# A selective-scan layer on eight cores: first B evacuation moved to VectorE, the first output chunk over eight slots, x_in's silu waiting per block, LayerNorm sums ahead of the silus

### What is the reference?

```python
xn = layernorm(x)                               # x: (16, 2048, 1024)
x_and_res = xn @ in_proj_w.T + in_proj_b        # 2 x 1024 wide
x_in, res = silu(x_and_res[..., :1024]), x_and_res[..., 1024:]
ssm = x_in @ x_proj_w.T + x_proj_b              # delta (16), B (1024), C (1024)
delta = clip(softplus(ssm[..., :16] @ dt_proj_w.T + dt_proj_b), 1e-5, 0.1)
# along the sequence, for each channel and each of 16 states:
h = clip(h * clip(exp(A * delta), 1e-6, 1) + B * delta * x_in, -100, 100)
y = sum(h, over states) * C + D_param * x_in
out = x + (y * silu(res)) @ out_proj_w.T + out_proj_b + ffn(xn)   # ffn: a 1024 x 1024 matrix from small factors
```

### Which lines change?

Four edits. The schedule of the first output chunk is the one of the others (one block in each of slots 8 to 15), for which the store of the feed-forward matrix moves ahead of the loads of weights in slot 7, and the casts of the last two blocks of the output weights from slot 7 to slot 6. Slot 0's B is evacuated by VectorE, with a semaphore of its own; ScalarE evacuates the small delta projection ahead of chunk 1's LayerNorm factors, after loading the exponential's table with a dummy activation, and of chunk 1's four applies on VectorE two stand behind the first scan. x_in's silu of block m waits for yb of block m two chunks back, where block 0 waited for all eight. In the slots of `var_at` the sums stand ahead of the silus.

```diff
--- before.py
+++ after.py
@@ -52,10 +52,9 @@
                 st_at[f + t] += [(c, t)]
                 ap_at[f + NTT + t] += [(c, t)]
             var_at[f + NTT - 1] = c
-        first = ((), (0,), (1,), (2,), (3,), (4,), (5,), (6, 7))
         last = ((), (0,), (1,), (2, 3), (4, 5), (6,), (7,))
         others = tuple((m,) for m in range(DCH))
-        for q, ms in enumerate(first if c == 1 else last if c == NCH - 1 else others):
+        for q, ms in enumerate(last if c == NCH - 1 else others):
             out_at[b + DCH + q] += [(c - 1, m) for m in ms]
     for i in range(8):
         wf_at[4 + i // 2] += [(0, i)]
@@ -168,7 +167,7 @@
         pe_T, pe_w, pe_f, pe_y = sem("pe_T"), sem("pe_w"), sem("pe_f"), sem("pe_y")
         act_xT, act_w, act_f = sem("act_xT"), sem("act_w"), sem("act_f")
         v_win, v_ap, v_xT, v_fin = sem("v_win"), sem("v_ap"), sem("v_xT"), sem("v_fin")
-        v_bn, v_mv = sem("v_bn"), sem("v_mv")
+        v_bn, v_mv, v_B0 = sem("v_bn"), sem("v_mv"), sem("v_B0")
         act_x, act_dl, act_e, act_ln = sem("act_x"), sem("act_dl"), sem("act_e"), sem("act_ln")
         act_B, act_C, act_R, act_o = sem("act_B"), sem("act_C"), sem("act_R"), sem("act_o")
         act_da, act_st, act_rl, act_rs = sem("act_da"), sem("act_st"), sem("act_rl"), sem("act_rs")
@@ -316,6 +315,12 @@
                     sy.dma_start(
                         out=bass.AP(u[p], SEG + 2, [[GW, 128], [SEG, GRP - 1], [1, TC]]),
                         in_=bass.AP(u[p], 2, [[GW, 128], [0, GRP - 1], [1, TC]])).then_inc(d_u[p], 16)
+                if s == 7:
+                    sy.wait_ge(act_w, 16)
+                    for i in range(2):
+                        sy.dma_start(
+                            out=bass.AP(wos_d, i * 4 * 128 * 2 * D + D, [[2 * D, 128], [128 * 2 * D, 4], [1, D]]),
+                            in_=bass.AP(wf16[i], 0, [[DCH * TC, 128], [D, 4], [1, D]])).then_inc(d_wff, 16)
                 for (c, m) in out_at[s + 1]:
                     load_wo(c, m)
                 if s < NOUT:
@@ -334,12 +339,6 @@
                     for i in range(2):
                         sy.dma_start(out=ft(g2[i], 0, D)[0:64, :],
                                      in_=g2_d.ap()[:, i * D:(i + 1) * D]).then_inc(d_g, 16)
-                if s == 7:
-                    sy.wait_ge(act_w, 16)
-                    for i in range(2):
-                        sy.dma_start(
-                            out=bass.AP(wos_d, i * 4 * 128 * 2 * D + D, [[2 * D, 128], [128 * 2 * D, 4], [1, D]]),
-                            in_=bass.AP(wf16[i], 0, [[DCH * TC, 128], [D, 4], [1, D]])).then_inc(d_wff, 16)
 
                 if s == NSL - 11:
                     sy.wait_ge(d_wos, 16 * DCH)
@@ -408,7 +407,7 @@
                     gp.wait_ge(d_u[(s + 1) % 2], 16 * ((s + 1) // 2))
                     if s + 2 < DCH:
                         load_weights(s + 2)
-                    for m in ((), (), (0,), (1,), (2,), (3,), (4, 5), (6, 7))[s]:
+                    for m in ((), (), (0,), (1,), (2,), (3,), (4, 5, 6, 7), ())[s]:
                         cast_wo(m)
             for (c, m) in out_at[NSL - 1]:
                 accumulate(c, m)
@@ -471,8 +470,10 @@
                     te.wait_ge(v_win, 11)
                 else:
                     te.wait_ge(d_wx[kk], 16)
-                if s >= 1:
-                    te.wait_ge(act_B, s)
+                if s == 1:
+                    te.wait_ge(v_B0, 1)
+                elif s >= 2:
+                    te.wait_ge(act_B, s - 1)
                 for k in range(DCH):
                     mm = te.matmul(pB[:, :], w_x[kk][:, k * 128:(k + 1) * 128],
                                    seg(xin[c % 2], k), start=(k == 0), stop=(k == DCH - 1))
@@ -557,7 +558,7 @@
                     elif m == 1:
                         te.wait_ge(act_ln, NSL)
                     elif m == 2:
-                        te.wait_ge(act_B, NSL)
+                        te.wait_ge(act_B, NSL - 1)
                     elif m == 4:
                         te.wait_ge(act_C, NSL)
                     elif m == 5:
@@ -735,8 +736,7 @@
             ln_nmr(1)
             v.wait_ge(v_nmr, 3)
             v.wait_ge(pe_T, NTT)
-            for t in range(3):
-                ln_apply(1, t)
+            ln_apply(1, 0)
 
             def clip_carry(s, n0):
 
@@ -769,6 +769,8 @@
                 if 0 <= s - 1 and keeps(s - 1):
                     clip_carry(s - 1, 8)
                 if s == 0:
+                    ln_apply(1, 2)
+                    ln_apply(1, 3)
                     evac_xT(1, 0)
                     evac_xT(1, 1)
                 z, w = s - 1, s + 1
@@ -797,9 +799,15 @@
                     if c == 1 and k == 0:
                         v.wait_ge(d_wff, 32)
                     v.tensor_mul(seg(yb[c % 2], k), pS[z % 2][:, :], rs[z % 2][:, :]).then_inc(v_y, 1)
+                if w == 0:
+                    v.wait_ge(pe_B, 1)
+                    v.tensor_scalar(Bf[0][:, :], pB[:, :], cc(C_BB), None, op0=ALU.add).then_inc(v_B0, 1)
                 if w < NSL:
                     v.wait_ge(v_t1, w + 1)
-                    v.wait_ge(act_B, w + 1)
+                    if w:
+                        v.wait_ge(act_B, w)
+                    else:
+                        v.wait_ge(v_B0, 1)
                     if w >= 2:
                         v.tensor_mul(u[w % 2][:, 2:SEG], Bf[w % 2][:, :], t1[w % 2]).then_inc(v_u, 1)
                     else:
@@ -807,7 +815,7 @@
                                      Bf[w][:, :].unsqueeze(1).broadcast_to([128, 4, TC]),
                                      t1[w].unsqueeze(1).broadcast_to([128, 4, TC])).then_inc(v_u, 1)
                 if s == -1:
-                    ln_apply(1, 3)
+                    ln_apply(1, 1)
                 if s in var_at:
                     ln_var(var_at[s])
                 if s - 1 in var_at:
@@ -873,9 +881,9 @@
 
             def silu_x(c, m):
                 sc.wait_ge(pe_x, c * DCH + m + 1)
-                if c >= 2 and m == 0:
+                if c >= 2:
                     sc.wait_ge(pe_C, (c - 1) * DCH)
-                    sc.wait_ge(v_y, (c - 1) * DCH)
+                    sc.wait_ge(v_y, (c - 2) * DCH + m + 1)
                 sc.activation(seg(xin[c % 2], m), bank(("x", c, m))[:, :], AF.Silu,
                               bias=cc(C_BIN + m)).then_inc(act_x, 1)
 
@@ -919,7 +927,7 @@
                     sc.wait_ge(v_win, 8)
                     sc.wait_ge(v_ac, 2)
                     sc.wait_ge(v_ini, 7)
-                if n0 % 8 == 0:
+                if n0 % 8 == 0 and (s or n0):
                     if s >= 1:
                         sc.wait_ge(v_scan, scans(s - 1, n0 + 8))
                     lead(s, n0)
@@ -929,8 +937,12 @@
 
             for m in range(DCH):
                 silu_x(0, m)
+            sc.activation(msq[:, 1:2], eps_c[:, :], AF.Exp)
+            sc.wait_ge(v_win, 8)
+            sc.wait_ge(v_ini, 7)
+            lead(0, 0)
+            dl_evac(0)
             ln_rstd(1)
-            dl_evac(0)
             def steps_B(w):
                 sc.wait_ge(pe_dt, w + 1)
                 sc.activation(pDT[:, :], pDT[:, :], AF.Exp, bias=cc(C_BDT + w % DCH)).then_inc(act_e, 1)
@@ -938,6 +950,8 @@
                 if w >= 2:
                     sc.wait_ge(v_t1, w - 1)
                 sc.activation(dl[w % 2][:, :], pDT[:, :], AF.Ln, bias=1.0).then_inc(act_ln, 1)
+                if w == 0:
+                    return
                 sc.wait_ge(pe_B, w + 1)
                 if w >= 2:
                     sc.wait_ge(v_u, w - 1)
@@ -1023,8 +1037,11 @@
                 evac_pre(pre_at[s - 1][-2:])
                 if s % DCH == 6 and s // DCH + 1 < NCH:
                     dl_evac(s // DCH + 1)
+                if s in var_at:
+                    sums_x(s)
                 silus(s)
-                sums_x(s)
+                if s not in var_at:
+                    sums_x(s)
                 if s + 1 < NSL:
                     da_exp(s + 1, 0, 8)
                 if s in var_at:
```

### What did one profiled run look like?

How to read it: one execution, slowest core, us unless ns; L and a number is a source line. 1 busy time by engine, 2 the same in 40 slices (tenths; PEclk the granted TensorE clock), 3 DMA queues, 4 the chain that set the end, 5 groups by cost and what they waited for, 6 DMA issues and landing times.

```text
span 1363.6 us, 16197 instructions; the slowest of 8 cores (1356.6 to 1363.6 us)
## 1 busy us (share of the span) xinstructions
PE 1164.1 (85%) x4392; PEld 458.4 (34%) x4392; DVE 1323.4 (97%) x699; ACT 1193.0 (87%) x1900; POOL 72.2 (5%) x101
## 2 busy tenths in 40 slices
PE   5686977899898878889978899879989787998986
PEld 3232432333233333333333333323323333333332
DVE  5899999999989999999999999999999999999997
ACT  3899899999889998899989999899988888888872
POOL 1001000000000000000000000000000000011000
PEclk9777777878788897787788887888878999787879
DMA  9548667557665355444545435534544435456432
GB/s 282 96 94 148 132 120 201 116 104 150 137 128 147 103 136 146 121 120 136 145 118 139 135 101 155 151 85 139 139 118 111 116 87 152 106 118 160 120 93 70
DMA packets 126248, 176.44 MB, mean 129 GB/s; under 512 B 31232, under 2 KB 87104, under 8 KB 126160
## 3 DMA queue, kind: packets, MB, share of 16 engines
q1 hardware_dynamic: 112480, 150.49, 38.2%
q0 software_dynamic: 13680, 24.91, 14.3%
HBM read 101.45 MB, written 35.65 MB: 101 GB/s over the span
## 4 chain that ended last, share of the span: by engine, by line
DVE 29%; issue 25%; PE 22%; ACT 14%; DMA 7%; SPq 1%; DVEq 1%; ACTq 0%
DVE h L762 24%; PE pS L511 8%; ACT da L927 8%; DMA u<-u 5%; PE pB L477 3%; PE pC L487 2%; DVE pS L779 2%; DMA xin<-x 1%; PE pO L525 1%; PE pO L522 1%; ACT L927 1%; ACT xtile L836 1%; PE pR L497 1%; PE pX L445 1%; PE pX L525 1%
## 5 line engine op out<-in xcount | busy, mean ns | idle before, releaser
L762 DVE TENSOR_TENSOR_SCAN h<-da,u 128x4112 f16<-128x4112 f16 (+1 forms) x134 | 1110.7, 8328 | 10.4 <-ACT da L927 9.7
L927 ACT ACTIVATE da<-dl,consb 128x512 f16<-128x512 f16 x1024 | 640.2, 709 | 0.8
L511 PE MATMUL pS<-h,eye 128*128 128x512 f16 x1024 | 318.6, 466 | 167.6 <-DVE h L762 166.2
L511 PEld LDWEIGHTS pS<-h,eye 128*128 128x128 f16 x1024 | 107.3, 111 | 361.6 <-issue 343.7
L477 PE MATMUL pB<-xin,wx 128*128 128x512 f16 x512 | 148.9, 444 | 0.4 <-ACT Bf L944 0.4
L497 PE MATMUL pR<-xnT,win 128*128 128x512 f16 x512 | 145.7, 437 | 0.0
L487 PE MATMUL pC<-xin,wx 128*128 128x512 f16 x512 | 138.9, 421 | 0.0
L375 POOL DMA_DIRECT2D yt<-ost x56 | 47.9, 866 | 1053.5 <-ACT ost L982 979.9
L958 ACT ACT_TABLE_LOAD x64 | 82.1, 1283 | 18.1 <-PE pR L497 16.9
L445 PE MATMUL pX<-xnT,win 128*128 128x512 f16 x328 | 87.5, 415 | 3.2 <-DMA xnT<-xn 1.9
L497 PEld LDWEIGHTS pR<-xnT,win 128*128 128x128 f16 x512 | 56.2, 110 | 80.9 <-issue 67.8
(11 more groups left out here) (145 smaller groups left out, 948.6 us busy)
## 6 DMA issues: line engine op xcount, KB each, us to landing
u<-u SPq DMA_DIRECT2D x62, 896.0 KB, 5.3
wo<-wos SPq DMA_DIRECT2D x56, 512.0 KB, 6.2
xtile<-x SPq DMA_DIRECT2D x48, 512.0 KB, 6.2
yt<-xt SPq DMA_DIRECT2D x56, 256.0 KB, 6.9
yt<-ost POOLq DMA_DIRECT2D x56, 256.0 KB, 4.3
wx<-w_x POOLq DMA_DIRECT2D x15, 256.0 KB, 6.9
xnT<-x SPq DMA_DIRECT2D x4, 512.0 KB, 7.1
da<-w_in SPq DMA_DIRECT2D x4, 512.0 KB, 11.4
```

Of the source, the lines that this page charges most:

```text
L511: mm = te.matmul(pS[s % 2][:, :], eye[:, :], h[:, n * SEG + 2:(n + 1) * SEG], start=(n == 0), stop=(n == NST - 1))
L762: v.tensor_tensor_scan(h[:, n0 * SEG:n1 * SEG], da[:, n0 * SEG:n1 * SEG], u[p][:, 0:(n1 - n0) * SEG], 0.0, op0=ALU.mult, op1=ALU.add).then ...
L927: sc.activation(da[:, n * SEG + 2:(n + 1) * SEG], dl[s % 2][:, :], AF.Exp, scale=cc(C_AL + k * NST + n)).then_inc(act_da, 1)
```

### What were the times without the change?

| What | Value |
|---|---|
| median of 3 runs | 1363.91 us (1363.37 to 1364.22) |
| the profiled execution's own time | 1365.09 us |
| its span on the slowest core (core 0) | 1363.6 us |
| spans of the 8 cores | 1356.6 to 1363.6 us |
| VectorE (DVE) busy | 1323.4 us (97%) |
| ScalarE (ACT) busy | 1193.0 us (87%) |
| TensorE (PE) busy | 1164.1 us (85%) |
| scans on VectorE (L762), 134 of them | 1110.7 us |
| x_in's silu on ScalarE waiting for yb of VectorE | 15.5 us, 5 times, longest 3.5 us |

### What was predicted before the run?

The prediction took VectorE, busy 97% of the span, to bound the kernel. Head 3.5, slot 3 2.2 and chunk starts 7 sum to 12.7 us off 1363.9, so 1351.5 us, range 1347 to 1357.

### What happened to the run time?

The edit hardly moved the run time (-0.34%).

The changed kernel takes 1359.22 us (median of 6, 1356.88 to 1360.36), the kernel before 1363.72 us in the runs beside it (median of 6): ratio 0.9966, 95% interval 0.9953 to 0.9978. That is 4.5 us off, where 12.7 us were forecast. The profiled execution took 1359.16 us; its slowest core is now core 3 with a span of 1357.6 us, and the others lie between 1349.6 and 1356.8 us.

A forecast was written before the change was run, and what follows sets the result against it.

The forecast's parts named there:

- the 0.8 us that had been counted as a gain in the same place: Slot 9 to 10: a gain of 0.8 us, in one of the forecast's three lines of chunk starts.
- the spread of the first output chunk: Before slot 17's first scan: the 4.20 us stop, one slot after two output blocks in one slot, goes.
- the head: Start of the kernel: first scan some 5 us earlier, two applies (1.54 us) moved behind it, about 3.5 us stay.
- chunk starts: VectorE's waits for the exponentials at chunk starts, 9.7 us in seven stops: 7 of 8 us counted as gain.
- Slot 3: VectorE's 2.5 us wait for the sums of squares goes with the sums ahead of the silus; 2.2 us counted.
- the later chunk starts: Slots 25, 33, 41: stops after x_in's silu waiting for the last yb, relaxed by the wait per block; 2.8 us.
- The feared cost of the later silus: Five later slots with sums first: silus 2.5 us later hold TensorE's banks, stops reach VectorE (12.5 us); slower 0.03.

### Why was the prediction wrong?

The direction was right and the mechanism of each gain was too, in the main; the size was not. Forecast were 12.7 us, measured 4.5 us (1363.72 to 1359.22). The sum held only gains, and one piece of the change that it priced at nothing, the place of the store of the feed-forward matrix, makes a new stop of VectorE that takes back 3.3 us on a mean core and 5.3 us on the one that ends last. To slot 63 a mean core gained 5.6 us. Of what is missing there, the new stop (with the 0.8 us that had been counted as a gain in the same place) makes 4.1 us; the spread of the first output chunk, read from one core, 1.9 us; the head 1.4 us (a little more than the 7.1 us that are missing, since the forecast had taken 0.8 us off its chunk starts).

**The main cause.** To start the first output chunk in slot 8, its weights must be loaded in slot 7, and so the 2 MB store that they are read from was moved to the front of that slot in the sync queue, ahead of the transpose that feeds block 0 of the next x_in. With the store alone moved in the kernel before, the kernel became 0.50% slower (1370.74 against 1363.90 us, interval 0.35 to 0.65%), and the stretch from slot 9 to 10 grew from 21.06 to 26.58 us on a mean core. With the store put back behind the transpose in the changed kernel, and the load of output weights with it, the stop was gone (20.23 us for that stretch, against 24.34) and the kernel took 1356.26 us against 1363.90 us before the change: a ratio of 0.9944 (0.9927 to 0.9960) where the change had 0.9966 (0.9953 to 0.9978). With that load alone put behind the transpose, 1.2 to 4.4 us of stop stayed. The chain is TensorE waiting for the transpose (6.30 us on the slowest core), ScalarE for TensorE's block (7.73 us), the exponentials behind that block in ScalarE's program, and VectorE's first scan of slot 9 (6.06 us).

**Two halves of it.** The transpose goes out later: 11.8 to 13.4 us after slot 7's second scan starts, by core, against 9.1 to 10.5 before the change, since the load of output weights ahead of it in the queue waits for the store. And it lands more slowly: 5.3 to 7.9 us after its issue, against 3.3 to 5.6 us before the change and 3.1 to 3.5 us in the changed kernel with the store behind it. In the changed kernel itself the store has landed by then (on the slowest core 12.2 us after that scan's start, where the transpose goes out at 13.4); what lies right ahead of the transpose there is what the same wait had held, the load of output weights (12.3) and a copy of x into the output (12.7, landing 8.1 us later). With that load put behind the transpose and the wait left in place, the transpose still took 4.1 to 7.8 us, behind the copy alone; what the copy costs was not tried. Taking the load and its wait out of the transpose's way let it out early, but it then met the store in flight and landed after 9.2 to 10.1 us; the ratio, 0.9960, cannot be told from the change's 0.9966. Of the two orders tried with the store in front, the one that let the store land first was without the stop on two cores, the other on none. The Trainium skill, "DMA: Bandwidth & Descriptors", section "Queues, rings and completion order", says that on each DMA engine the descriptors of one issuing queue are consumed in ring order; the runs agree in that a transpose issued 7 to 8 us behind a 2 MB store lands 6 us later than one issued ahead of it. Its first packets start 2.7 to 6.0 us after its issue there, and 1.1 to 1.2 us with the store behind it. What each single DMA engine does in that time no run here shows.

**The spread of the first output chunk.** The forecast took the 4.20 us stop before slot 17's first scan, one slot after two output blocks in one slot, as something "which the spread removes". The stop is gone on all cores. But it was read from one core: the 4.20 us stood on core 0 alone, the other seven had 1.5 to 2.5 us there, and the mean core gained 2.3 us. Nor is all of that the spread's: the spread alone on the kernel before shortens this stretch by 1.35 us on a mean core and leaves a stop of 0.84 us, which goes only with the other edits. With what the spread costs in slot 9 it was a loss: it alone made the kernel before slower by 0.25% (interval 0.14 to 0.36%), and with the old schedule, the old place of the store and the rest of the change kept, the kernel took 1354.92 us (ratio 0.9948, 0.9934 to 0.9961).

**The head.** "The first scan some 5 us earlier" was too much: 3.5 us on a mean core (47.23 to 43.71 us), and after the two applies moved behind it (1.51 us) 2.1 us were left, where 3.5 us were counted. It varies from run to run: in the profiled runs with this head slot 1's multiplication of delta and x_in starts at 51.1 to 52.7 us (means over the cores), without it at 53.2 to 53.7 us. Why it varies was not followed up.

**Slot 3 and the later chunk starts** came near the forecast on a mean core: the sums ahead of the silus end the wait for the sums of squares, and slots 1 to 9 give 1.9 us (2.2 counted). This term too had been read on core 0, with its wait of 2.5 us; the other cores had 0.6 to 2.3 us, and the stretch gave 0.5 to 3.7 us by core. x_in's silu with a wait per block gives 0.96, 0.66 and 1.20 us at slots 25, 33 and 41 (2.8 counted). The feared cost of the later silus did not come: from slot 10 to 17 and from 42 to 53, with such slots in them, the stretches agree within 0.1 us.

**The slowest core.** The sum was taken on the core that ended last before. In the profiled execution it did end earlier by 10.5 us (1363.6 to 1353.1 us), near the forecast; but core 3, which had ended at 1359.2 us with only 1.5 us of the stop that the spread removes, now meets the 6.06 us stop and ends at 1357.6 us, and that sets the time. Which core ends last changes from run to run: in the six runs of the changed kernel it was core 3, 0, 4, 2, 4 and 2.

### What carries over to other kernels?

When a store or a load moves forward in a queue, list what stands behind it there until the end of the slot and who waits for that; a wait in the queue and a large transfer in flight both delay it, and a transfer of 10 us ahead of a 3 us one is a price even where no engine waits for the large one. What a wait has held goes out in one bunch behind it, so that a small transfer at the end of the bunch is late twice. Read a wait that is to be removed on all cores before it goes into a sum: the time is that of the core that ends last afterwards, which need not be the one that ended last before. Where an edit needs another one to be possible (here the earlier store for the earlier output), price the second one as well.

### What had not been expected of the hardware

A transpose by DMA of a 128x1024 tile took 3.1 to 3.5 us to land with the 2 MB store issued behind it and the DMA engines idle just before it, 3.3 to 5.6 us (kernel before) where two casting transfers of output weights were still landing as well, 9.2 to 10.1 us with the store issued 7 to 8 us ahead of it on the same queue, and 10.3 to 13.5 us with that store ahead and the two casting transfers beside it.

The eight matmuls of x_in's block ran slower too in the changed kernel: on its eight cores they took 3.2 to 3.6 us, after 2.4 to 6.3 us of idle, at a granted clock of 0.50 to 0.58 (0.50 is 1.2 GHz, 1.00 is 2.4 GHz). Right behind another block's matmuls they took 1.9 to 2.3 us at 0.81 to 1.00, both in the kernel before and with the store put back. So the block itself took 3.34 us on the slowest core, 1.1 to 1.5 us more than in those two kernels, beside the wait. It was not so everywhere: with only the load put behind the transpose, one core ran the block in 1.89 us at 1.00 after 3.72 us of idle.
